# Another order for the first four tiles and for the passage to the row pairs, five of seven low forms on VectorE from tile 23 on, and the last rows in four transfers a half

## The chip, the cores and the metric

One core of one Trainium2 chip runs the program. The metric is the device time of one execution in microseconds, lower is better. Times inside the execution are read from the hardware profile of one such run and count from its first instruction.

## The reference

One layer of a graph network over 8192 nodes with 256 features. `adj` is an 8192 x 8192 matrix of zeros and ones.

```python
h   = relu(layernorm(x))                     # x: 8192 x 256, float32
deg = adj.sum(axis=1, keepdims=True)
x1  = (adj @ h) / deg
out = x + concat([x1, h], axis=1) @ weight + bias     # weight: 512 x 256
```

The kernel uses that (adj @ h / deg) @ W1 is adj @ (h @ W1) / deg: it first makes g = h @ W1 and z = x + h @ W2, and then out = adj @ g / deg + z + bias.

## The kernel before

**First stage, 32 tiles of h.** Tile j is 256 rows of x (two sub-tiles of 128). For each tile:

- VectorE: `norm_stats(j)` (L441 and L444, mean and variance); `norm_scale(g)` (L451 to L460) makes the scale and offset for a group of tiles (groups of one, one, two, then four tiles; group 3 is tiles 4 to 7, group 4 is tiles 8 to 11).
- ScalarE: `sqrt_var(g)` (L344) ahead of `norm_scale(g)`, then `relu(j)` (L352, two instructions).
- TensorE: `transpose_h(j)` (L672, four transposes).
- ScalarE `high_hT(j)` (L359) and VectorE `low_hT(j)` (L465) split the transposed tile into a high and a low fp16 part.
- TensorE: `weigh(j)`, 12 matmuls for g (half 0) and 12 for z (half 1; L686 and L692), into `p_gz[j % 2]`: acc_a for even tiles, acc_b for odd ones. Half 0 of tile j waits for `g_out`, half 1 for `z_done`, both of tile j-2.
- ScalarE `take_g(j)` (L371) copies g out; it waits until the low forms of tile j-3 are done on VectorE (`form_ready`) and on GpSimd (`form_rest`), since `gt` has three buffers. VectorE `make_z(j)` (L472) makes z, which SyncE stores to `out` in HBM.
- GpSimd: `right_sums(j)` (L278, L280, L281), three sums of blocks of g. ScalarE: `high_forms(j)` (L378), the high fp16 half of seven blocks. The low half is `forms[:, j, 0:3]` on VectorE (`low_forms`, L477) and `forms[:, j, 3:7]` on GpSimd (`low_rest`, L271).

Every engine has its order written out by hand as a loop over steps s. In step s, VectorE does make_z(s-1), norm_scale if s is in NORM_AT (s = 1, 5, 9, ... for groups 3, 4, 5, ...), low_hT(s+1), norm_stats by the table STATS_AT, low_forms(s-3). ScalarE does high_hT(s+1), take_g(s-1), high_forms(s-2), relu(s+3), sqrt_var. GpSimd does low_rest(s-3), right_sums(s-1), and in steps 26 to 29 one of the four DMAs (L284) of a block of adj. TensorE does transpose_h(s+1), weigh(s). Ahead of the loop stand tiles 0 and 1 and part of 2 and 3.

**Second stage, 32 row pairs.** A pair of 128-row groups of adj is multiplied with g by a seven-product scheme (products M1 to M7 with sums of blocks on both sides). A pair has 4 chunks; a chunk is 7 products of 8 matmuls (L702). VectorE makes the left blocks: `blocks(p, c, r, m)` (stream transposes L515, L519) and `left_sum(p, c, i)` (L527, L531, L535). The accumulators lie in the same PSUM banks as `p_gz`: M1 and M2 in acc_a[:, 0], M6 and M4 in acc_a[:, 1], M7 in acc_b[:, 0], M5 in acc_b[:, 1], M3 in acc_c. So chunk (0, 0) may write acc_a when tile 30 is out of it, and acc_b when tile 31 is:

```python
pe.wait_ge(g_out, NQ - 1); pe.wait_ge(z_done, NQ - 1)   # ahead of M1, M2
pe.wait_ge(g_out, NQ);     pe.wait_ge(z_done, NQ)       # ahead of M5
```

ScalarE empties the accumulators once a pair (L408), GpSimd `combine` and VectorE `finish` make the rows, and SyncE sends them (L224) and loads z for the next (L219). The last pair has orders of its own (`last_chunks` on TensorE, `finish_last` on VectorE), and SyncE sends its rows in two transfers of 128 partitions (L248), each when its half `res[:, m]` is ready.

## Time and profile before

| what | before |
|---|---|
| median of 3 runs | 913.28 us (912.98 to 913.3) |
| the profiled execution | 913.09 us, its span 911.4 us |
| TensorE busy | 888.2 us (97%), 8066 matmuls |
| VectorE busy | 814.8 us (89%) |
| GpSimd busy | 483.5 us (53%) |
| ScalarE busy | 173.4 us (19%) |
| mean granted TensorE clock | 0.997 |
| first matmul, last matmul | 7.78 us, 904.79 us |

The span runs from the first to the last instruction; 1.69 us of the execution's time lie outside it. Busy shares are averages over the two stages, of which the first takes some 115 us. Matmuls overlap, so the time from start to start (about 0.109 us in a chunk) is shorter than the time shown for one of them.

### The profile page before, as it was taken

How to read it: one execution, taken by the hardware profiler on the slowest of the kernel's cores; microseconds unless marked ns; L12 is line 12 of the kernel's file. 1: busy time of each engine (PE TensorE's matmuls, PEld its weight loads, DVE VectorE, ACT ScalarE, POOL GpSimd, SP SyncE). 2: the span in 40 equal slices, each digit the busy share in tenths (PEclk: the TensorE clock that was granted, in tenths of full speed). 3: DMA queues.
4: the chain of work that ended last, by engine and by line, in shares of the span. 5: the costliest groups of instructions: out<-in, count | busy, mean ns of one | idle time of the engine just before them, and what ended most of it. 6: DMA issues, size and time to landing. Idle time of an engine off the chain costs nothing.

```text
span 911.4 us, 20994 instructions
## 1 busy us (share of the span) xinstructions
PE 888.2 (97%) x8066; PEld 790.1 (87%) x8066; DVE 814.8 (89%) x1074; ACT 173.4 (19%) x331; POOL 483.5 (53%) x613
## 2 busy tenths in 40 slices
PE   4999989999999999999999999999999999999997
PEld 3999868888888888888888888888888888888886
DVE  7999999899988989888888888889899888889996
ACT  4999711111111110001111111111100001111110
POOL 1999974554445455455555544444554555554430
PEclk9999999999999999999999999999999999999999
DMA  8854779999999999999999999999999999999921
GB/s 228 225 170 125 146 154 211 221 220 219 193 180 195 202 192 191 191 189 190 199 200 193 191 191 190 179 196 199 196 191 190 190 188 198 201 194 193 187 63 35
DMA packets 93536, 168.78 MB, mean 185 GB/s; under 512 B 10312, under 2 KB 11976, under 8 KB 93512
## 3 DMA queue, kind: packets, MB, share of 16 engines
q0 software_dynamic: 69632, 134.23, 81.1%
q1 hardware_dynamic: 23448, 33.84, 13.0%
q10 hardware_dynamic: 432, 0.39, 0.1%
q8 instruction: 14, 0.23, 0.1%
q14 instruction: 10, 0.08, 0.0%
HBM read 285.87 MB, written 16.78 MB: 332 GB/s over the span
## 4 chain that ended last, share of the span: by engine, by line
PE 94%; DVE 4%; DMA 0%; ACT 0%; issue 0%; SPq 0%; DVEq 0%
PE acc_a L702 49%; PE acc_b L702 25%; PE acc_c L702 12%; PE acc_a L686 3%; PE acc_b L686 2%; PE acc_a L692 1%; PE p_t L672 1%; PE acc_b L692 1%; DVE forms L477 1%; DVE stats L441 1%; DVE ring L465 0%; DVE stage L472 0%; DMA stage<-in_x_dram 0%; DVE mv L444 0%; DVE ring L531 0%
## 5 line engine op out<-in xcount | busy, mean ns | idle before, releaser
L702 PE MATMUL acc_a<-forms,ring 128*128 128x256 f16 x4096 | 489.5, 273 | 0.3 <-ACT work L371 0.3
L702 PEld LDWEIGHTS acc_a<-forms,ring 128*128 128x128 f16 x4096 | 400.2, 98 | 49.6 <-ACT work L371 0.6
L284 POOL DMA_DIRECT2D stage<-in_adj_dram x256 | 149.1, 584 | 250.4 <-DVE ring L519 217.1
L702 PE MATMUL acc_b<-forms,ring 128*128 128x257 f16 (+1 forms) x2048 | 266.6, 273 | 3.4 <-DVE stage L472 3.4
L702 PEld LDWEIGHTS acc_b<-forms,ring 128*128 128x128 f16 x2048 | 200.1, 98 | 28.1 <-issue 3.7
L519 DVE STREAM_TRANSPOSE ring<-stage 128x1024 uint32<-128x1024 uint32 x128 | 156.1, 1220 | 40.8 <-PE acc_c L702 40.5
L408 ACT ACTIVATE work<-acc_a 128x512 f32<-128x512 f32 x64 | 38.3, 599 | 670.3 <-PE acc_a L702 670.3
L531 DVE TENSOR_TENSOR ring<-ring 128x2048 f16<-128x2048 f16 x128 | 159.7, 1248 | 4.3
L515 DVE STREAM_TRANSPOSE ring<-stage 128x1024 uint32<-128x1024 uint32 x128 | 158.4, 1237 | 0.1
L702 PE MATMUL acc_c<-forms,ring 128*128 128x257 f16 x1024 | 133.7, 273 | 0.0
L535 DVE TENSOR_TENSOR ring<-ring 128x1024 f16<-128x1024 f16 x128 | 111.4, 870 | 4.4
L299 POOL TENSOR_TENSOR work<-work,biasb 128x512 f32<-128x512 f32 x32 | 42.8, 1338 | 135.4 <-DMA work<-out_dram 135.3
L702 PEld LDWEIGHTS acc_c<-forms,ring 128*128 128x128 f16 x1024 | 99.4, 97 | 13.2
L527 DVE TENSOR_TENSOR ring<-ring 128x1024 f16<-128x1024 f16 x128 | 94.3, 737 | 4.3
L186 POOL TENSOR_TENSOR work<-work 128x896 f32<-128x896 f32 x31 | 65.4, 2108 | 5.2 <-ACT work L408 4.8
L191 POOL TENSOR_TENSOR work<-work 128x256 f32<-128x256 f32 x31 | 43.7, 1410 | 2.4
L271 POOL TENSOR_TENSOR forms<-work,forms 128x512 f16<-128x512 f32 x32 | 37.7, 1178 | 0.0
L352 ACT ACTIVATE ring<-stage,work 128x256 f32<-128x256 f32 x64 | 34.7, 596 | 2.6 <-DVE work L460 2.6
L686 PE MATMUL acc_a<-ring 128*128 128x256 f16 x256 | 34.0, 277 | 1.0 <-DVE ring L465 1.0
L686 PE MATMUL acc_b<-ring 128*128 128x256 f16 x256 | 33.2, 273 | 0.6 <-DVE ring L465 0.6
L672 PE MATMUL p_t<-work,ring 128*128 128x128 f32 x128 | 20.3, 283 | 11.6 <-ACT ring L352 11.6
L378 ACT ACTIVATE forms<-work 128x896 f16<-128x896 f32 x32 | 30.5, 952 | 5.4 <-POOL work L281 5.4
(71 smaller groups left out, 521.4 us busy)
## 6 DMA issues: line engine op xcount, KB each, us to landing
stage<-in_adj_dram POOLq DMA_DIRECT2D x256, 512.0 KB, 8.9
out_dram<-stage SPq DMA_DIRECT2D x64, 128.0 KB, 2.1
work<-out_dram SPq DMA_DIRECT2D x128, 64.0 KB, 3.2
out_dram<-work SPq DMA_DIRECT2D x124, 64.0 KB
stage<-in_x_dram SPq DMA_DIRECT2D x60, 128.0 KB, 2.8
stage<-in_x_dram SPq DMA_DIRECT2D x6, 64.0 KB, 3.0
ring<-in_L_gnn_weight_dram SPq DMA_DIRECT2D x2, 128.0 KB, 3.1
ring<-in_L_gnn_weight_dram ACTq DMA_DIRECT2D x1, 256.0 KB, 3.3
```

The source lines that it names most:

```text
L186: step(1, eng.tensor_tensor(pc[:, :, 0:H], pc[:, :, 0:H], pc[:, :, H:2 * H], ALU.add))
L191: step(5, eng.tensor_tensor(cb[:, 1:4:2], cb[:, 4:6], pc[:, M5:M5 + 1, 0:H].broadcast_to([P, 2, H]), ALU.subtract))
L284: pool.dma_start(stage[K * q:K * q + K, slot], adj_v[p, y, q]).then_inc(staged[slot], 16)
L299: pool.tensor_tensor(zt[:, :, :], zt[:, :, :], biasb[:, :].rearrange("p (a f) -> p a f", a=1).broadcast_to([P, 2, FO]), ALU.add)\
L408: nc.scalar.activation(dst, src, ACT.Copy).then_inc(evac, 1)
L515: nc.vector.transpose(ring_u[:, b, A11:A12 + 1], stage_u[:, slot, 0, :, :, w:w + CW])\
L519: nc.vector.transpose(ring_u[:, b, A21:A22 + 1], stage_u[:, slot, 1, :, :, w:w + CW])\
L527: nc.vector.tensor_tensor(ring[:, b, S1], ring[:, b, A21], ring[:, b, A22], ALU.add)\
L531: nc.vector.tensor_tensor(ring[:, b, S3:S2 + 1:S2 - S3], ring[:, b, A11:S1 + 1:S1 - A11], ring[:, b, A21:A11 + 1:A11 - A21], ALU.subtract) ...
L535: nc.vector.tensor_tensor(ring[:, b, S4], ring[:, b, A12], ring[:, b, S2], ALU.subtract)\
L686: nc.tensor.matmul(out[:, u], hT[:, j % 2, a, u, c, :], wparts[:, 0, c, cols], start=(u == 0 and c == 0 and a == 0), stop=False, skip_grou ...
L702: last = nc.tensor.matmul(acc[to], ring_e[:, b, left, w, :, e], forms[:, 2 * (8 * y + w0 + w) + e, right, 0:width], start=(fresh and c == ...
```

## The change

- **First tiles.** On VectorE norm_stats(4) to (7) stay where they are, but low_hT(2) comes ahead of norm_scale(3) and make_z(0); low_hT(3) and make_z(1) follow, and norm_stats(8) and (9) move to step 3, (10) and (11) to step 4. On ScalarE relu(3), high_hT(2) and take_g(0) come ahead of sqrt_var(3), and take_g(1) ahead of relu(4). On TensorE half 0 of weigh(1) comes ahead of transpose_h(2), half 1 behind it.
- **Passage.** On VectorE left_sum(0, 0, 0) moves to step 30, one more ahead of make_z(31), and the transposes of chunk (0, 1) and low_forms(29) to (31) go behind make_z(31). On TensorE the product M4 of chunk (0, 0) comes ahead of the wait for tile 31. On GpSimd load_next(1, 1, 1) comes ahead of the waits for all forms.
- **Low forms.** From tile 23 on VectorE makes five low blocks and GpSimd two; up to tile 22 they make three and four as before.
- **Last pair.** TensorE makes M4 and M6 ahead of M5; the evacuation and the sums follow that order. Each half of the last rows goes in four transfers of 32 partitions, two from SyncE and two from ScalarE.

```diff
...
     GB = 3
-    DB = 3
+    LATE = 23
     STATS, RELU, TRANS, EVAC, TOP, REST = 7, 3, 1, -1, -2, -3
...
     NORM_AT = {j0 - 3: g for g, (j0, j1) in enumerate(GROUPS) if j0 >= 4}
-    STATS_AT = {0: (4, 5, 6, 7), 1: (8,), 2: (9,), 3: (10,), 4: (11,), **{j - STATS: (j,) for j in range(12, NQ)}}
+    STATS_AT = {3: (8, 9), 4: (10, 11), **{j - STATS: (j,) for j in range(12, NQ)}}
     LOAD_AT = 26
...
         sent = sem("sent")
+        def split_at(j):
+
+            return 5 if j >= LATE else 3
+
         def after(eng, s, v):
...
                 sp.wait_ge(fin_done, 2 * NP - 1 + m)
-                sp.dma_start(row_v[NP - 1].rearrange("g k (m f) -> g k m f", m=2)[:, :, m], res[:, m]).then_inc(sent, 16)
-            sp.wait_ge(sent, 16 * Q * (NP - 1) + 32)
+                for g in range(2):
+                    sp.dma_start(row_v[NP - 1, g].rearrange("k (m f) -> k m f", m=2)[:, m], res[K * g:K * g + K, m])\
+                      .then_inc(sent, 16)
+            sp.wait_ge(sent, 16 * Q * (NP + 1))
         @block.gpsimd
...
                 pool.wait_ge(form_high, j + 1)
-                pool.tensor_tensor(forms[:, j, DB:7, H:2 * H], gt[:, j % GB, DB + 1:8], forms[:, j, DB:7, 0:H],
+                d = split_at(j)
+                pool.tensor_tensor(forms[:, j, d:7, H:2 * H], gt[:, j % GB, d + 1:8], forms[:, j, d:7, 0:H],
                                    ALU.subtract).then_inc(form_rest, 1)
...
             load(1, 0, 2)
+            load_next(1, 1, 1)
             pool.wait_ge(bias_in, 16)
...
             def pair(p, r):
-                load_next(p + 1, 1, r + 1)
                 if not isinstance(p, int) or p > 0:
+                    load_next(p + 1, 1, r + 1)
                     combine(pool, p - 1)
...
             relu(2)
-            for s in STEPS:
-                if 0 < s and s + TRANS < NQ:
+            relu(3)
+            high_hT(2)
+            take_g(0)
+            sqrt_var(3)
+            high_hT(3)
+            take_g(1)
+            relu(4)
+            high_forms(0)
+            relu(5)
+            for s in range(3, NQ - TOP):
+                if s + TRANS < NQ:
                     high_hT(s + TRANS)
...
                 take(acc_done, p * 3 + 2, pc[:, M6:M4 + 1:M4 - M6, 0:256], acc_a[:, 1].rearrange("p (s f) -> p s f", s=2))
-                if not isinstance(p, int) or p < NP - 1:
-                    take(acc_done, p * 3 + 3, pc[:, M7, 0:256], acc[M7])
+                take(acc_done, p * 3 + 3, pc[:, M7, 0:256], acc[M7])
                 take(used_b, p * CHUNKS + CHUNKS, pc[:, M3], acc[M3])
+
+            def last_pair():
+
+                p = NP - 1
+                act.wait_ge(combined, p)
+                take(used_a, p * CHUNKS + CHUNKS, pc[:, M1:M2 + 1, 0:256], acc_a[:, 0].rearrange("p (s f) -> p s f", s=2))
+                take(acc_done, p * 3 + 1, pc[:, M6:M4 + 1:M4 - M6, 0:256], acc_a[:, 1].rearrange("p (s f) -> p s f", s=2))
+                take(acc_done, p * 3 + 2, pc[:, M5], acc[M5])
+                take(used_b, p * CHUNKS + CHUNKS, pc[:, M3], acc[M3])
+                for m in range(2):
+                    act.wait_ge(fin_done, 2 * p + 1 + m)
+                    for g in range(2, Q):
+                        act.dma_start(row_v[p, g].rearrange("k (m f) -> k m f", m=2)[:, m], res[K * g:K * g + K, m])\
+                           .then_inc(sent, 16)
             pair(0)
...
                 pair(p)
-            pair(NP - 1)
+            last_pair()
         @block.vector
...
                 dve.wait_ge(form_high, j + 1)
-                nc.vector.tensor_tensor(forms[:, j, 0:DB, H:2 * H], gt[:, j % GB, 1:DB + 1], forms[:, j, 0:DB, 0:H],
+                d = split_at(j)
+                nc.vector.tensor_tensor(forms[:, j, 0:d, H:2 * H], gt[:, j % GB, 1:d + 1], forms[:, j, 0:d, 0:H],
                                         ALU.subtract).then_inc(form_ready, 1)
...
             norm_scale(2)
-            for s in STEPS:
-                if 0 <= s + EVAC < NQ:
-                    make_z(s + EVAC)
+            for j in range(4, 8):
+                norm_stats(j)
+            low_hT(2)
+            norm_scale(3)
+            make_z(0)
+            low_hT(3)
+            make_z(1)
+            for s in range(3, NQ):
+                make_z(s + EVAC)
                 if s in NORM_AT:
                     norm_scale(NORM_AT[s])
-                if 0 < s and s + TRANS < NQ:
+                if s + TRANS < NQ:
                     low_hT(s + TRANS)
...
                     blocks(0, 0, 0, FILL_AT.index(s))
-                if s == NQ:
-                    blocks(0, 1, 0, 0)
-                    blocks(0, 1, 0, 1)
-                if s > NQ:
-                    left_sum(0, 1, s - NQ - 1)
-                if 0 <= s + REST < NQ:
-                    low_forms(s + REST)
-                if s == NQ - 1:
-                    for i in range(3):
-                        left_sum(0, 0, i)
-            left_sum(0, 1, 2)
+                low_forms(s + REST)
+                if s == NQ - 2:
+                    left_sum(0, 0, 0)
+            left_sum(0, 0, 1)
+            make_z(NQ - 1)
+            left_sum(0, 0, 2)
+            chunk(0, 1, 0)
+            for j in range(NQ + REST, NQ):
+                low_forms(j)
             def finish_last():
...
                 nc.vector.tensor_tensor(cb[:, 0], pc[:, M1, 0:H], pc[:, M2, 0:H], ALU.add)
-                step(2, joined(2, slice(M5, M5 + 1)))
-                step(3, nc.vector.tensor_scalar(deg[:, 1:2], pc[:, M5, 256:257], dscale[:, 0:1], None, ALU.mult))
+                step(2, joined(2, slice(M6, M4 + 1, M4 - M6)))
+                step(3, nc.vector.tensor_tensor(cb[:, 4], pc[:, M1, 0:H], pc[:, M6, 0:H], ALU.add))
+                step(4, joined(3, slice(M5, M5 + 1)))
+                step(5, nc.vector.tensor_scalar(deg[:, 1:2], pc[:, M5, 256:257], dscale[:, 0:1], None, ALU.mult))
                 nc.vector.reciprocal(rdeg[:, 1:2], deg[:, 1:2]).then_inc(rdeg_ready, 1)
-                step(4, joined(3, slice(M6, M4 + 1, M4 - M6)))
-                step(5, nc.vector.tensor_tensor(cb[:, 4], pc[:, M1, 0:H], pc[:, M6, 0:H], ALU.add))
                 nc.vector.tensor_tensor(cb[:, 1:4:2], cb[:, 4:5].broadcast_to([P, 2, H]),
...
                 last.then_inc(hT_done, 1)
-            def weigh(j):
+            def weigh(j, halves=(0, 1)):
                 pe.wait_ge(hT_ready, j + 1)
-                for i, taken in enumerate((g_out, z_done)):
+                for i in halves:
+                    taken = (g_out, z_done)[i]
                     after(pe, taken, j - 1)
...
                 product(c, A12, B21, M2, False).then_inc(used_a, 1)
+                if isinstance(p, int) and p == 0:
+                    pe.wait_ge(blocks_ready, n + 1)
+                    product(c, A22, T4, M4, True)
                 if isinstance(p, int) and p == 0 and first:
...
                 free(3)
-                product(c, A22, T4, M4, True)
+                if not isinstance(p, int) or p > 0:
+                    product(c, A22, T4, M4, True)
                 pe.wait_ge(s23_ready, n + 1)
...
                     product(c, A12, B21, M2, False).then_inc(used_a, 1)
-                pe.wait_ge(s1_ready, n + 3)
-                product(2, S1, T1, M5, True)
-                pe.wait_ge(s1_ready, n + 4)
-                product(3, S1, T1, M5, True).then_inc(acc_done, 1)
                 for c in (2, 3):
+                    pe.wait_ge(blocks_ready, n + c + 1)
                     product(c, A22, T4, M4, True)
...
                 product(3, S2, T2, M6, False).then_inc(acc_done, 1)
+                product(2, S1, T1, M5, True)
+                product(3, S1, T1, M5, True).then_inc(acc_done, 1)
                 for c in (2, 3):
...
             nc.tensor.matmul(p_max[:, 0:P], ones, spread, start=True, stop=True).then_inc(wmax_all, 1)
-            for j in range(NQ):
+            transpose_h(1)
+            weigh(0)
+            weigh(1, (0,))
+            transpose_h(2)
+            weigh(1, (1,))
+            for j in range(2, NQ):
                 if j + TRANS < NQ:
                     transpose_h(j + TRANS)
-                if j >= 0:
-                    weigh(j)
+                weigh(j)
             pe.wait_ge(g_out, NQ - 1)
...
```

## Rows read from the trace of the kernel before

**Rows 1.** Waits of TensorE up to 145 us: total us, times, longest us.

```profile
PE acc_b L702 <- DVE stage L472: 3.4, 1, 3.4
```

**Rows 2.** Windows: us, PE, PEld, DVE, ACT, POOL busy, PEclk, DMA share, GB/s.

```profile
22.77:35.00 12.23, 12.23 (x112) 11.15 (x113) 11.58 (x37) 12.06 (x22) 10.96 (x17) 1.00 0.92 235
```

**Rows 3.** Timeline of the first tiles: start us, us, engine, line, operation.

```profile
18.10 0.66 PE L672 MATMUL p_t<-work,ring 128*128 128x128 f32 x4 [1.71 <-ACT ring L352]
...
20.54 0.72 DVE L472 SCALAR_TENSOR_TENSOR stage<-acc_a,unscale,stage 128x512 f32<-128x512 f32 x1
...
22.03 0.68 DVE L465 TENSOR_TENSOR ring<-p_t,ring 128x512 f16<-128x512 f32 x1
...
22.15 1.09 ACT L352 ACTIVATE ring<-stage,work 128x256 f32<-128x256 f32 x2 [0.22 <-DVE work L460]
...
22.77 1.05 PE L686 MATMUL acc_a<-ring 128*128 128x256 f16 x8 [0.96 <-DVE ring L465]
...
24.11 0.94 ACT L378 ACTIVATE forms<-work 128x896 f16<-128x896 f32 x1
...
26.04 0.60 ACT L359 ACTIVATE ring<-p_t 128x512 f16<-128x512 f32 x1
...
27.28 0.75 DVE L441 BATCH_NORM_STATS2 stats<-stage 128x6 f32<-128x256 f32 x2
...
28.23 0.66 DVE L477 TENSOR_TENSOR forms<-work,forms 128x384 f16<-128x384 f32 x1
...
31.87 0.74 DVE L472 SCALAR_TENSOR_TENSOR stage<-acc_a,unscale,stage 128x512 f32<-128x512 f32 x1
...
32.53 0.20 DVE L451 RECIPROCAL acc_c<-work 128x8 f32<-128x8 f32 x1
...
33.38 0.68 DVE L465 TENSOR_TENSOR ring<-p_t,ring 128x512 f16<-128x512 f32 x1
```

**Rows 4.** Timeline of GpSimd among the first tiles.

```profile
22.02 0.73 POOL L278 TENSOR_TENSOR work<-work 128x256 f32<-128x256 f32 x1 [6.85 <-ACT work L371]
...
23.36 0.46 POOL L281 TENSOR_TENSOR work<-work 128x128 f32<-128x128 f32 x1
```

**Rows 5.** Timeline, VectorE's low forms beside GpSimd.

```profile
34.93 0.61 DVE L477 TENSOR_TENSOR forms<-work,forms 128x384 f16<-128x384 f32 x1
...
100.64 2.46 DVE L477 TENSOR_TENSOR forms<-work,forms 128x384 f16<-128x384 f32 x1
...
100.86 1.14 POOL L271 TENSOR_TENSOR forms<-work,forms 128x512 f16<-128x512 f32 x1
...
101.94 0.73 POOL L278 TENSOR_TENSOR work<-work 128x256 f32<-128x256 f32 x1
```

**Rows 6.** Timeline of the passage to the row pairs.

```profile
114.81 1.91 PE L702 MATMUL acc_a<-forms,ring 128*128 128x256 f16 x16 [0.30 <-ACT work L371]
...
115.23 1.61 DVE L527 TENSOR_TENSOR ring<-ring 128x1024 f16<-128x1024 f16 x1
...
119.29 0.74 DVE L472 SCALAR_TENSOR_TENSOR stage<-acc_b,unscale,stage 128x512 f32<-128x512 f32 x1
...
120.13 1.49 PE L702 MATMUL acc_b<-forms,ring 128*128 128x257 f16 x8 [3.42 <-DVE stage L472]
...
126.18 1.91 PE L702 MATMUL acc_a<-forms,ring 128*128 128x256 f16 x16
```

**Rows 7.** A window behind the passage's wait, columns as in rows 2.

```profile
121.30:122.50 1.20, 1.20 (x8) 0.80 (x7) 1.20 (x2) 0.00 (x0) 1.04 (x4) 0.50 0.95 251
```

**Rows 8.** Timeline of the end: SyncE issues the second half.

```profile
906.60 0.54 SPq L248 DMA_DIRECT2D out_dram<-work  x1
```

**Rows 9.** SyncE's wait at the end: total us, times, longest us.

```profile
SPq L64 <- DMA out_dram<-work: 3.9, 1, 3.9
```

**Rows 10.** One line's issues (L213): from issue to landing.

```profile
DMA to landing us min/median/max: 1.9/2.1/8.1
```

**Rows 11.** A window of the end, columns as in rows 2.

```profile
908.00:909.00 1.00, 0.00 (x0) 0.00 (x0) 0.00 (x0) 0.00 (x0) 0.00 (x0) 1.00 0.27 84
```

## The prediction

> **What bounds the kernel now.** I read the page first: TensorE is busy 97% of the span, so time can only come from matmuls that start earlier. The waits of TensorE come next: one long wait lies between the stages, 3.4 us, and it ends with make_z(31) on VectorE [rows 1]. The windows say whether the first stage has gaps: from weigh(2) on, four tiles take 12.23 us with TensorE busy all of it, 3.06 a tile [rows 2]. The timeline then gives the orders at the three places that the change touches: the first tiles [rows 3, 4], VectorE beside GpSimd [rows 5], the passage and the end [rows 6, 8]. The windows behind the passage's wait show the granted clock [rows 7]. The row pairs themselves (some 780 us) run from matmul to matmul, and the change leaves them alone.
>
> **First tiles: an early lead that VectorE takes back.** Before, weigh(2) starts at 22.77, released by low_hT(2) at 22.03; ahead of that VectorE makes z(0) at 20.54 and then stands by for norm_scale(3) [rows 3]. After, low_hT(2) takes the place of z(0): 20.54, with 0.70 to the matmul as before, weigh(2) at 21.3, 1.5 us early. norm_scale(3) starts when it did (it hangs on the four norm_stats), z(0) ends at 22.8. Half 1 of weigh(2), due 12 matmuls later at 22.6, waits 0.2 for it.
>
> What is late next is low_hT(6), since it stands behind all the VectorE work of steps 1 to 5, and that work is the same as before. So I add up VectorE's new idle time. Pitches from start to start: make_z 0.66 (31.87 to 32.53), norm_scale 0.85 (32.53 to 33.38), norm_stats 0.95 (27.28 to 28.23) [rows 3], low_hT 0.60, low_forms 0.43 when alone (in rows 5 it ends at 103.10, and the GpSimd instruction that it waited for at 102.67).
>
> - z(1) ends near 23.95, z(2) runs 24.3 to 24.95. low_hT(4) needs high_hT(4), and ScalarE has relu(4) (from 22.15 in both, as it hangs on norm_scale(3); pitch 1.0), high_forms(0) and relu(5) (together 1.93, 24.11 to 26.04) ahead of it: high_hT(4) runs from 25.1, low_hT(4) from 25.7. VectorE idles 0.75 here. Before, norm_stats(8) and (9) filled this time.
> - norm_stats(8) and (9) bring low_forms(0) to 28.2. GpSimd got g of tile 2 at 26.2; right_sums takes 1.80 (22.02 to 23.82 [rows 4]), so it is done at 28.05 and low_rest(1) starts, 1.14 long (L271 in rows 5). An operation of VectorE with two inputs in SBUF waits for GpSimd's, as in rows 5: low_forms(0) waits to 29.1, 0.9 of idle time. take_g(3) needs it, so GpSimd's next sums come late as well, and low_forms(1) meets low_rest(2) in the same way, some 0.5.
> - Idle in all some 2.5 us, against some 0.8 before (two waits of 0.2 for ScalarE, two of 0.2 within low forms, the rest single tenths). low_hT(6) starts at 33.38 + 1.7 = 35.1, and weigh(6) at 35.8. Before it started at 22.77 + 4 x 3.06 = 35.0, with 0.9 to spare behind low_hT(6). So TensorE is not ahead but 0.8 late, and it keeps this to the end of the stage, where VectorE has some 0.4 a step to catch up.
>
> The meeting hangs on 0.2 us: if low_forms(0) comes just ahead of low_rest(1), both waits fall away, and low_hT(6) comes at 33.7, weigh(6) at 34.4 or later. Bounds: 1.5 gained (the lead holds), 2 lost (one more such meeting). I take a loss of 0.7.
>
> The Trainium skill (SBUF — State Buffer, section "SBUF: two separate sides") calls the shared ports an exclusive lock that goes to whichever instruction starts first, for the whole instruction. In rows 5 the low form of 100.64 started ahead of L271 (100.86) and still ended behind L278, while that of 34.93 went ahead of the next L271; the trace agrees on the lock, not always on the order. By the rule alone a low form waits for one instruction at most, 1.1 us, and low_forms(28) and the sum behind it in the passage wait 0.5 less: 908.4.
>
> **Tiles 23 to 31.** low_forms grows from 0.43 to 5/3 of it, 0.72; low_rest falls from 1.14 to between 0.57 (half) and 0.73 (L278, as wide, rows 5). Here GpSimd's step is 3.65 us because of a 0.6 us DMA issue and 0.13 of gap, more than TensorE's 3.06, and VectorE runs in step with it, since each low form gets through only behind L278. The new step is 3.65 - 0.5 + 0.3 = 3.45 for steps 26 to 29. That saves 0.8 in all; weigh(31), which before came 0.3 late, comes on time. Otherwise VectorE's longer low form is hidden: its norm_stats, 0.95 a step, have ended by step 25. Without that cover it would cost 0.3 a tile.
>
> **Passage.** I keep the clock of before here (shift of the first tiles left out). weigh(31) ends at 114.1. left_sum(0, 0, 0) now stands in step 30 ahead of z(30), which the first product needs: low_forms(27) ends near 113.5 (behind the same L278), the sum takes 0.7 to 1.6 [115.23 in rows 6], z(30) ends near 115.3. So chunk (0, 0) starts at 115.4, 0.6 later than the 114.81 of before. Three products without a wait (M1, M2 and now M4, 0.87 each) last to 118.0. VectorE meanwhile does low_forms(28) (0.72 and a wait of 0.5), one sum (1.22 and a wait of 0.7), z(31) (0.66): done at 119.1 to 119.5, against 120.03. TensorE waits 1.2 instead of 3.4, then the last four products take 3.5: chunk (0, 1) starts at 122.9. Before, at 126.18 [rows 6]. Gain 3.3.
>
> Half of it is the clock. Behind the wait before, TensorE is granted half its clock for a while (0.50 in the window of rows 7, that is 1.2 of 2.4 GHz): the five products from 120.13 to 126.18 take 6.05 instead of 5 x 0.875 = 4.4. In the first tiles TensorE stood idle for 1.7 us ahead of 18.10 [rows 3] and the four transposes behind it took 0.66, no longer than later ones, so waits of 1.3 and 1.2 should not bring the clock down. What moved behind z(31), the two transposes, three sums and low_forms(29) to (31), is 2.4 + 2.6 + 2.2 = 7.2, to 126.9; chunk (0, 1) meets each of them in time, and chunk (0, 2), due at 129.0, needs the transposes that end its first half at 128.1. It lies under products with under 1 us to spare: without that cover each us late is a us lost. Bounds: 5.9 gained (no wait at all: 114.1 + 6.13 = 120.2), 0.9 (M4 alone moves, z(31) no earlier, the clock falls as before). GpSimd issues load_next(1, 1, 1), four DMAs in 2.3, earlier and with nothing behind it that anyone waits for; I cost it at nothing.
>
> **End.** The matmuls are the same; M6 and M4 now leave ahead of M5, so the sums behind the last evacuation are a little shorter. I take nothing (bounds 0 and 0.3 gained). The transfers matter: the second half is issued at 906.60 [rows 8], and SyncE waits 3.9 behind the issue [rows 9], to 911.0, so 4.4 from issue to landing. Stores of 32 partitions (L213, four times the bytes of a new piece) land 2.1 after their issue, 1.9 at best [rows 10]. SyncE issues two pieces, the second behind the first, one issue being 0.54 [rows 8]: 906.60 + 0.54 + 2.1 = 909.25. ScalarE issues its two at the same time. Gain 1.75; bounds 2.5 (1.9 to land, no second issue in the way), and 0.5 lost, the issue alone.
>
> By the Trainium skill (DMA: Bandwidth & Descriptors, "How many engines (k)") a transfer is cut by its slowest dimension, which is 4 for the transfer of before and 32 now, so 16 engines work instead of 4. The trace of before agrees, with a DMA share of 0.27 at the end [rows 11]. By it alone the 3.1 us that 0.26 MB took at 84 GB/s would shrink to 0.8, and the gain be 1.8 with the extra issue: the same term within its error.
>
> **Sum.** Span 911.4 + 0.7 - 3.3 - 1.75 = 907.05; with the 1.69 outside the span 908.7. That execution took 913.09, the median is 0.19 above it: 908.9.
>
> **Rivals.**
>
> - *The lead holds.* low_forms(0) slips in ahead of low_rest(1); the first tiles gain 0.3 to 1.4 instead of losing 0.7: 906.8 to 907.9. For it: 0.2 us decides. Against: the 0.75 of idle time does not hang on it.
> - *The passage saves little.* The sums and the longer low forms meet GpSimd's sums each time (before, L527 took 1.61 against 0.69 alone), z(31) is no earlier and the clock falls again: gain 0.9, 911.3.
> - *The last transfers don't get faster*, because what counts is the traffic's last write and not the number of engines: 910.7.
> - *Slower: a loop of waits.* low_forms(j) waits for low_rest, take_g(j+3) for low_forms(j) (0.6), right_sums(j+3) for it (1.80), then low_rest again (1.14) and the low form (0.43): 4.0 a tile against 3.06. If VectorE comes back just behind right_sums every time, from tile 5 on, each tile costs 0.9. Five and a half tiles eat the gain of 5.05 left without the first tiles' loss, and from 8 on the kernel is slower by over 0.2%; held for 20 tiles it takes 927. Against: VectorE's own way back is 2.2 us (make_z, low_hT, norm_stats), within 0.2 of the 2.0 after which a gap is there, so such a loop is unstable.
>
> **Chances.** The forecast 0.55 (its own range 907.9 to 909.9), the lead holds 0.21, little from the passage 0.09, slow transfers 0.09, the loop 0.06, half of it within 0.2%. 0.2%, 1.8 us, is about what a measurement of this kernel can tell from no change. Faster 0.92, same 0.05, slower 0.03. The range takes in all but the loop and the far ends: 906.4 to 911.0.
>
> **What would show it.** First tiles: weigh(2) near 21.3, but weigh(6) at 35.8 with TensorE waiting for low_hT(6); a wait of low_forms(0) of some 0.9 beside L271. Tiles 26 to 29: low forms of 0.7 to 2.2 us, GpSimd steps of 3.45. Passage: waits of 1.3 and 1.2 in place of 3.4, no window at 0.50, chunk (0, 1) 3.3 earlier against weigh(31). End: 2.6 from SyncE's last wait to the landing instead of 4.4. Wrong would make it a TensorE wait in steps 9, 13 or 17, a chunk (0, 2) that waits for its transposes, or a first-tile lead that holds.

## The result and the profile after

The changed kernel takes 908.15 us in the median of 6 runs, the one before 913.13 beside it: ratio 0.9945, 95% interval 0.9933 to 0.9958. The forecast was 908.9. One of the six executions took 2420.78 us, for a reason that no trace shows; the ratio leaves it out, and the median of the other five is 908.01. The profiled execution took 908.42 us, its span is 906.7 (before 911.4); the page has TensorE busy 98%. In the traces of kernels with the new order of the first tiles, weigh(2) starts anywhere between 20.57 and 21.44, so a few tenths of a microsecond between two traces mean nothing.

The waits of TensorE up to 145 us (total us, times, longest) answer to [rows 1]: the 3.4 us for make_z(31) are gone. In their place stand 1.1 us for ScalarE's take_g(31) (L379). Among the tiles TensorE now waits 2.3 us for low_hT (L495), 1.7 of it in one piece; before it was 1.6 (1.0 ahead of weigh(2), 0.6 ahead of weigh(31)).

```profile
PE acc_a L722 <- DVE ring L495: 2.0, 2, 1.7
...
PE acc_b L738 <- ACT work L379: 1.1, 1, 1.1
...
PE acc_b L722 <- DVE ring L495: 0.3, 1, 0.3
```

The first tiles in the timeline answer to [rows 3 and 5]: weigh(2) at 21.02, low_hT(4) with 0.47 of idle time ahead of it, low_forms(0) (L508, 1.35 instead of 0.66) held up by low_rest(1) (L278), low_forms(1) in the same way, low_hT(6) at 34.60 and weigh(6) at 35.34, behind a wait of 1.68.

```profile
21.02 1.05 PE L722 MATMUL acc_a<-ring 128*128 128x256 f16 x8 [0.30 <-DVE ring L495]
...
25.29 0.69 DVE L495 TENSOR_TENSOR ring<-p_t,ring 128x512 f16<-128x512 f32 x1 [0.47 <-ACT ring L367]
...
27.57 1.13 POOL L278 TENSOR_TENSOR forms<-work,forms 128x512 f16<-128x512 f32 x1
...
27.76 1.35 DVE L508 TENSOR_TENSOR forms<-work,forms 128x384 f16<-128x384 f32 x1
...
32.15 1.02 DVE L508 TENSOR_TENSOR forms<-work,forms 128x384 f16<-128x384 f32 x1
...
34.60 0.68 DVE L495 TENSOR_TENSOR ring<-p_t,ring 128x512 f16<-128x512 f32 x1
...
35.34 1.05 PE L722 MATMUL acc_a<-ring 128*128 128x256 f16 x8 [1.68 <-DVE ring L495]
```

The passage, answering to [rows 6]: two GpSimd steps 3.45 apart (L278), low_forms(27) (L508) at 112.02, done after 1.05, weigh(31) at 112.16, chunk (0, 0) right behind it from 114.96 on, the three sums of right_sums(29) (L285, L287, L288) stretched beside VectorE's L562, make_z(31) (L502) already from 116.91 on, but high_forms(29) (L386) waiting 3.04 for those sums, take_g(31) (L379) behind it on ScalarE, and only then TensorE, at 118.83. Chunk (0, 1) starts at 122.35.

```profile
105.36 0.67 POOL L278 TENSOR_TENSOR forms<-work,forms 128x256 f16<-128x256 f32 x1
...
108.81 0.66 POOL L278 TENSOR_TENSOR forms<-work,forms 128x256 f16<-128x256 f32 x1
...
112.02 1.05 DVE L508 TENSOR_TENSOR forms<-work,forms 128x640 f16<-128x640 f32 x1
...
112.16 1.05 PE L722 MATMUL acc_b<-ring 128*128 128x256 f16 x8 [0.33 <-DVE ring L495]
...
113.55 1.23 POOL L285 TENSOR_TENSOR work<-work 128x256 f32<-128x256 f32 x1
...
114.86 1.05 POOL L287 TENSOR_TENSOR work<-work 128x128 f32<-128x128 f32 x1
...
114.96 2.78 PE L738 MATMUL acc_a<-forms,ring 128*128 128x256 f16 x24
...
115.52 1.47 DVE L562 TENSOR_TENSOR ring<-ring 128x2048 f16<-128x2048 f16 x1
...
115.99 1.32 POOL L288 TENSOR_TENSOR work<-work 128x128 f32<-128x128 f32 x1
...
116.91 0.74 DVE L502 SCALAR_TENSOR_TENSOR stage<-acc_b,unscale,stage 128x512 f32<-128x512 f32 x1
...
117.34 0.95 ACT L386 ACTIVATE forms<-work 128x896 f16<-128x896 f32 x1 [3.04 <-POOL work L288]
...
118.19 0.58 ACT L379 ACTIVATE work<-acc_b 128x512 f32<-128x512 f32 x1
...
118.83 1.06 PE L738 MATMUL acc_b<-forms,ring 128*128 128x257 f16 x8 [1.08 <-ACT work L379]
...
122.35 2.78 PE L738 MATMUL acc_a<-forms,ring 128*128 128x256 f16 x24
```

Later GpSimd issues eight transfers of adj from 125.89 on, load(1, 0, 2) and load_next(1, 1, 1). The first transpose of pair 1 (L546) waits 2.77 us for the former, and TensorE then waits too, 0.33 us for its first matmul (its weight load, on the PEld line, 0.61):

```profile
125.89 4.57 POOL L291 DMA_DIRECT2D stage<-in_adj_dram  x8
...
140.11 1.25 DVE L546 STREAM_TRANSPOSE ring<-stage 128x1024 uint32<-128x1024 uint32 x1 [2.77 <-DMA stage<-in_adj_dram]
...
141.41 1.64 PEld L738 LDWEIGHTS acc_a<-forms,ring 128*128 128x128 f16 x16 [0.61 <-DVE ring L546]
```

Two windows (columns as in rows 2) answer to [rows 7 and 11]: the clock stands at 1.00 behind the passage's wait, and at the end the DMA share is 0.50 instead of 0.27.

```profile
120.00:122.00 2.00, 2.00 (x20) 1.79 (x19) 1.94 (x2) 0.95 (x1) 1.92 (x4) 1.00 0.40 121
...
904.00:905.00 1.00, 0.00 (x0) 0.00 (x0) 0.00 (x0) 0.00 (x0) 0.00 (x0) 1.00 0.50 142
```

At the end, answering to [rows 8 and 9], VectorE's last two instructions run from 903.00 to 904.00 and SyncE waits 1.5 us instead of 3.9:

```profile
903.00 1.00 DVE L655 SCALAR_TENSOR_TENSOR work<-acc_b,rdeg,work 128x256 f32<-128x256 f32 x2
```

```profile
SPq L64 <- DMA out_dram<-work: 1.5, 1, 1.5
```

**Where the 4.7 us of span went.** The start of chunk (0, 1) moved from 126.18 to 122.35, 3.83 earlier. From there on the even distance of chunks is 6.13; the first two pairs lose 1.56 against it (0.18, 0.61, 0.65, 0.12 at chunks (0, 2), (1, 0), (1, 2), (1, 3)), which leaves 2.27; before, they lost nothing. From TensorE's last matmul to VectorE's end 0.30 are gained (VectorE's end moved from 906.57 to 904.00, which is 2.57, and 2.27 of it are counted already), from there to the end of the span 2.13 (4.83 to 2.70). Sum: 3.83 - 1.56 + 0.30 + 2.13 = 4.70.

### The profile page after: what moved, and what is told of

The parts are those of the page before. It is cut to its first block, busy times and chain, and to the rows that moved or that the text cites. A ratio compares the mean times of both kernels' runs of the same rounds, so it can differ in the third digit from the quotient of the medians.

```text
span 906.7 us, 21001 instructions
## 1 busy us (share of the span) xinstructions
PE 889.0 (98%) x8066; PEld 788.8 (87%) x8066; DVE 812.6 (90%) x1074; ACT 173.2 (19%) x331; POOL 482.9 (53%) x613
## 4 chain that ended last, share of the span: by engine, by line
PE 83%; POOL 9%; DVE 3%; DMA 2%; issue 1%; ACT 1%; ACTq 0%; DVEq 0%; POOLq 0%
PE acc_a L738 47%; PE acc_b L738 23%; PE acc_c L738 12%; POOL forms L278 3%; POOL work L285 2%; POOL work L287 2%; POOL work L288 2%; DMA stage<-in_adj_dram 1%; PE acc_a L722 1%; DVE stats L471 0%; POOL stage L291 0%; DVE ring L546 0%; DVE ring L550 0%; DMA stage<-in_x_dram 0%; DVE ring L558 0%
## 5 line engine op out<-in xcount | busy, mean ns | idle before, releaser
L562 DVE TENSOR_TENSOR ring<-ring 128x2048 f16<-128x2048 f16 x128 | 159.3, 1245 | 4.3
L546 DVE STREAM_TRANSPOSE ring<-stage 128x1024 uint32<-128x1024 uint32 x128 | 158.4, 1237 | 2.8 <-DMA stage<-in_adj_dram 2.8
L566 DVE TENSOR_TENSOR ring<-ring 128x1024 f16<-128x1024 f16 x128 | 109.6, 856 | 4.4
L558 DVE TENSOR_TENSOR ring<-ring 128x1024 f16<-128x1024 f16 x128 | 93.8, 733 | 4.4
L195 POOL TENSOR_TENSOR work<-work 128x256 f32<-128x256 f32 x31 | 40.3, 1299 | 2.4
L278 POOL TENSOR_TENSOR forms<-work,forms 128x512 f16<-128x512 f32 (+1 forms) x32 | 33.5, 1046 | 0.2
L386 ACT ACTIVATE forms<-work 128x896 f16<-128x896 f32 x32 | 30.3, 948 | 8.5 <-POOL work L288 7.6
L722 PEld LDWEIGHTS acc_a<-ring 128*128 128x128 f16 x256 | 25.0, 101 | 7.0 <-DVE ring L495 2.5
```

The costliest lines, as they stand in the source:

```text
L195: step(5, eng.tensor_tensor(cb[:, 1:4:2], cb[:, 4:6], pc[:, M5:M5 + 1, 0:H].broadcast_to([P, 2, H]), ALU.subtract))
L278: pool.tensor_tensor(forms[:, j, d:7, H:2 * H], gt[:, j % GB, d + 1:8], forms[:, j, d:7, 0:H], ALU.subtract).then_inc(form_rest, 1)
L546: nc.vector.transpose(ring_u[:, b, A11:A12 + 1], stage_u[:, slot, 0, :, :, w:w + CW])\
L558: nc.vector.tensor_tensor(ring[:, b, S1], ring[:, b, A21], ring[:, b, A22], ALU.add)\
L562: nc.vector.tensor_tensor(ring[:, b, S3:S2 + 1:S2 - S3], ring[:, b, A11:S1 + 1:S1 - A11], ring[:, b, A21:A11 + 1:A11 - A21], ALU.subtract) ...
L566: nc.vector.tensor_tensor(ring[:, b, S4], ring[:, b, A12], ring[:, b, S2], ALU.subtract)\
```

## The experiments

Twelve programs ran in three groups of four, each beside the kernel before on the same chip (its medians 912.70, 912.76 and 912.62). One of them, again, is the changed kernel itself. Edits are against the changed kernel unless said otherwise, and shortened: several calls stand in one line. The intervals reach 0.9 to 1.5 us to each side, so where two of these programs are less than that apart, their times alone do not part them.

| run | median us | ratio to before, 95% interval | span of its profile |
|---|---|---|---|
| u_first | 906.07 | 0.9928 (0.9911 to 0.9944) | 903.9 |
| u_tail | 910.29 | 0.9973 (0.9962 to 0.9983) | 907.8 |
| tail64 | 913.49 | 1.0010 (1.0001 to 1.0020) | 911.6 |
| u_late | 910.32 | 0.9977 (0.9966 to 0.9988) | 908.5 |
| early | 907.42 | 0.9944 (0.9928 to 0.9961) | 905.0 |
| u_pass | 909.54 | 0.9963 (0.9949 to 0.9977) | 908.8 |
| only_first | 914.79 | 1.0022 (1.0011 to 1.0033) | 913.1 |
| fill_b | 905.62 | 0.9922 (0.9905 to 0.9938) | 903.7 |
| again | 908.36 | 0.9958 (0.9945 to 0.9972) | 905.9 |
| u_ldn | 908.47 | 0.9959 (0.9946 to 0.9973) | 906.4 |
| u_first_early | 904.52 | 0.9917 (0.9904 to 0.9931) | 904.9 |
| fill_a | 905.81 | 0.9930 (0.9917 to 0.9944) | 903.7 |

### The first tiles: u_first and only_first

```diff
-# steps 3 and 4: norm_stats(8), (9); (10), (11)                                  # VectorE
+# steps 3 and 4: norm_stats(10); (11)
-norm_stats(4..7); low_hT(2); norm_scale(3); make_z(0); low_hT(3); make_z(1)      # VectorE
+norm_stats(4..7); make_z(0); norm_scale(3); low_hT(2); norm_stats(8); make_z(1); low_hT(3); norm_stats(9)
-relu(3); high_hT(2); take_g(0); sqrt_var(3); high_hT(3); take_g(1); relu(4)      # ScalarE
+relu(3); sqrt_var(3); high_hT(2); take_g(0); relu(4); high_hT(3); take_g(1)
-weigh(0); weigh(1, (0,)); transpose_h(2); weigh(1, (1,))                         # TensorE
+weigh(0); transpose_h(2); weigh(1)
```

> The changed kernel with the first four tiles in the order of before on VectorE, ScalarE and TensorE; all else changed. My theory: the new order is a small loss, since low_hT(6) comes late behind VectorE's idle time (weigh(6) 0.34 later than before in the changed kernel's trace, later tiles 0.5 to 0.6). So this kernel takes 0.3 to 0.6 us less than the changed one, 907.4 to 907.7, with weigh(6) back at 35.0 and no wait of TensorE in front of it. Rival: the lead at weigh(2) is worth something, and without it the kernel takes 0.5 to 1.5 us more, 908.5 to 909.5.

Measured: 906.07, some 2 us under the changed kernel (1.6 by the ratios, whose intervals overlap a little), where 0.3 to 0.6 was expected. TensorE waits for low_hT nowhere behind weigh(2), chunk (0, 0) starts at 113.97 (114.96 in the changed kernel), its wait inside is 0.49, and the pairs lose 0.30 instead of 1.56. So of the 2.8 us between the two spans 1.0 has come up by chunk (0, 0), 0.6 more by chunk (0, 1), and 1.3 in the first pairs.

The opposite edit to the kernel before, the new order alone:

> The kernel before with the new order of the first four tiles alone. Undoing that order in the changed kernel gave 2.1 us by the medians, more than the 0.5 at weigh(7). Theory: the order costs 0.5 to 1 us by itself in the first stage (weigh(6) 0.3 to 0.6 late, a few tenths more until tile 31), and the rest of the 2.1 was its effect on the new passage, where waits are short; here, with the old passage, the cost is 0.5 to 1.3 and the time 913.4 to 914.4. Rival: the order gains here, as weigh(2) comes 1.5 us earlier: 911.5 to 912.7.

Measured: 914.79, slower than before by 0.22% (0.11 to 0.33). The direction is that of the theory, the size lies above its range. Its timeline shows the cost growing: weigh(6) waits 1.67 and is 0.60 late (35.61, before 35.01), weigh(29) is 0.94 late (106.25, before 105.31), and the last two tiles add 0.74: weigh(31) starts at 113.39 (111.71 before) behind a wait of 0.84, chunk (0, 0) at 116.48 (114.81 before):

```profile
113.39 1.05 PE L703 MATMUL acc_b<-ring 128*128 128x256 f16 x8 [0.84 <-DVE ring L474]
...
116.48 1.91 PE L719 MATMUL acc_a<-forms,ring 128*128 128x256 f16 x16 [0.29 <-ACT work L371]
```

### Filling the idle time: fill_b and fill_a

```diff
-STATS_AT = {3: (8, 9), 4: (10, 11), ...
+STATS_AT = {4: (11,), ...
 make_z(1)
+norm_stats(8); norm_stats(9)
 for s in range(3, NQ): ...
     low_forms(s + REST)
+    if s == 3: norm_stats(10)
```

> The changed kernel with VectorE's idle time of the first tiles filled: norm_stats(8) and (9) between make_z(1) and make_z(2), norm_stats(10) behind low_forms(0), (11) in step 4; load(1, 0, 2) early as in the run of that name. Theory: VectorE's idle time, 0.3 + 0.5 for z(2) and high_hT(4), and the meeting of low_forms(0) with low_rest(1), 0.9, make low_hT(6) late. Filled, low_hT(6) ends at 32.9 to 34.0 instead of 35.3, weigh(6) starts at 33.5 to 34.2 and the lead of 1.0 to 1.5 us holds to tile 31: 904.5 to 905.8. Rival: the work moved ahead only moves the meeting with GpSimd, weigh(6) stays behind 34.9: 906.5 or more.

The load of pair 1 is early here too (next section). Measured: 905.62. VectorE has no idle time left between low_hT(4), low_forms(0) (L509, 0.73, not held up by low_rest), low_forms(1) (0.53) and low_hT(6) at 32.89, 1.7 us ahead of the changed kernel's. TensorE doesn't wait ahead of weigh(6), and transpose_h(31) stands at 107.10 against 108.60:

```profile
26.56 0.68 DVE L496 TENSOR_TENSOR ring<-p_t,ring 128x512 f16<-128x512 f32 x1
...
27.16 0.73 DVE L509 TENSOR_TENSOR forms<-work,forms 128x384 f16<-128x384 f32 x1
...
30.93 0.53 DVE L509 TENSOR_TENSOR forms<-work,forms 128x384 f16<-128x384 f32 x1
...
32.89 0.68 DVE L496 TENSOR_TENSOR ring<-p_t,ring 128x512 f16<-128x512 f32 x1
```

The smaller edit, with norm_stats(8) alone moved (9 in step 3, 10 and 11 in step 4):

> The changed kernel with only norm_stats(8) moved between make_z(1) and make_z(2), (9) in step 3, (10) and (11) in step 4, and load(1, 0, 2) early. Theory: one norm_stats fills the idle time of step 3 and brings low_forms(0) ahead of low_rest(1), but low_forms(1) still meets low_rest(2) behind two norm_stats: weigh(6) between those of the changed kernel (35.3) and of fill_b (33.9), near 34.3, and the time 905.6 to 906.8. Rival: any work in the idle time is enough, and it equals fill_b, 905.2 to 905.7.

Measured: 905.81, in the theory's range, and within 0.2 of fill_b, so the medians don't part the two. The profile does: low_forms(1) takes 1.49 where it took 0.53 in fill_b, and TensorE waits 0.69 ahead of weigh(6), where it waited 1.68 in the changed kernel and not at all in fill_b. weigh(6) starts at 33.86, no later than in fill_b (33.88), only because this execution's tiles started 0.87 earlier (weigh(2) at 20.57 against 21.44).

### The load of pair 1: early, u_ldn, again, u_first_early

```diff
 for s in STEPS:
+    if s == NQ + 1:
+        for b in range(12, 16):
+            pool.wait_ge(z_sent[b], 16 * Q)
+        load(1, 0, 2)
     if 0 <= s + REST < NQ:
         low_rest(s + REST)
 ...
-for b in range(12, 16):
-    pool.wait_ge(z_sent[b], 16 * Q)
-load(1, 0, 2)
 load_next(1, 1, 1)
```

> The changed kernel, but GpSimd issues load(1, 0, 2), adj for the first half of pair 1, two tiles of forms earlier: ahead of low_rest(30) instead of behind low_rest(31). In the changed kernel's trace it is issued at 125.89, VectorE waits 2.8 us for it at 140.1, and the first two row pairs lose 1.56 us against the even 6.13 a chunk. Theory: the late issue is the cause; issued some 2 us earlier, VectorE waits under 1 us, the first two pairs lose under 0.5 and the kernel takes 906.7 to 907.3 against 908.15. Rival: the load moved ahead behind it, load_next(1, 1, 1), takes its bandwidth, and the loss stays over 1 us.

Measured: issued at 123.31, VectorE's wait shrinks to 0.5 and the first pairs lose 0.18 instead of 1.56; the span is 1.7 shorter (905.0). The times can't show the gain: two of the four runs took 906.69 and 906.76, the other two 908.07 and 908.40, the median, 907.42, has nearly the ratio of the changed kernel, and no trace shows what the two long ones lost. The evidence is in the traces. Among those with the new passage the first pairs lose 1.5 to 1.8 where the load is issued at 125.6 or later (the changed kernel, tail64, u_ldn, u_late), and 0.2 to 0.3 where it is issued at 123.8 or earlier (again, u_tail, early, fill_a, fill_b, u_first). One stands apart, u_first_early, whose chunk (0, 2) waits for something else (below).

```profile
123.31 2.31 POOL L291 DMA_DIRECT2D stage<-in_adj_dram  x4
```

```profile
DVE ring L547 <- DMA stage<-in_adj_dram: 0.5, 1, 0.5
```

The load behind it put back (`load_next(1, 1, 1)` in `pair(0, 0)`):

> The changed kernel with load_next(1, 1, 1) back in pair 0 of GpSimd's program, behind the waits for all forms. Theory: it decides nothing, since the load that comes late is the one ahead of it; within 0.3 us of the changed kernel beside it. Rival A: it takes bandwidth from load(1, 0, 2), and undone the wait of VectorE shrinks and 0.5 to 1.3 us are gained. Rival B: its data is needed by chunk (1, 2), and undone the kernel loses 0.3 to 1.

Measured: 908.47 beside 908.36. VectorE's wait is 1.2 instead of 2.8, but not because the load lands sooner: it is issued at 125.62 and the transpose starts at 139.78, 14.2 us later, as in the changed kernel (125.89 and 140.11). The instruction ahead of the wait (L565, 2.23 instead of 0.69) takes up the difference. The pairs lose nearly the same, 1.52 against 1.56. So load_next(1, 1, 1) takes nothing from the load ahead of it, rival A is not borne out, and the edit decides nothing.

The changed kernel once more:

> The changed kernel once more, beside the runs below on one chip. Its trace before this had a span of 906.7 and a first-pairs loss of 1.56 us, another kernel with the same order up to the last pair (tail64) the same. Theory: the loss is part of the kernel, so 907.8 to 908.5, with load(1, 0, 2) issued near 125.9. Rival: it comes and goes with the moment of that issue, which varies by 2 us between runs, and the time is 906.7 to 907.3 in some of them.

Measured: 907.62 (the profiled execution) to 908.40. This profile has another case of the passage. low_forms(27) takes 2.26 (1.05 in the first trace), and chunk (0, 0) starts later (116.00), behind z(30), done at 115.90 (the profile names take_g(30), but that was done at 115.06). The wait inside is only 0.50 and ends with make_z(31) at 119.18, take_g(31) being done at 117.53. The load is issued earlier (123.84), and the pairs lose 0.30. So the loss is not in every execution: the rival is right on that, though this execution's time, 907.62, is not as low as it said, and the theory's range holds the median:

```profile
112.12 2.26 DVE L508 TENSOR_TENSOR forms<-work,forms 128x640 f16<-128x640 f32 x1
...
116.00 2.78 PE L738 MATMUL acc_a<-forms,ring 128*128 128x256 f16 x24 [0.95 <-ACT work L379]
...
123.84 4.57 POOL L291 DMA_DIRECT2D stage<-in_adj_dram  x8
```

The early load on the order of before:

> The changed kernel with the first four tiles in the order of before and load(1, 0, 2) early. With the order of before alone the load was issued at 121.8 already and the pairs lost 0.3. Theory: the early issue adds nothing here, and the time is that of u_first, 905.6 to 906.2 (1.7 to 2.4 under the changed kernel beside it). Rival: the two gains add, 904.5 to 905.3.

Measured: 904.52, the lowest median of all, 3.8 under the changed kernel beside it and in the rival's range. Whether it is two gains that add is not shown: u_first had only 0.30 to lose in its first pairs, and the ratios of the two (0.9928 and 0.9917) have overlapping intervals. The profiled execution is the slowest of its five (906.62; the others 904.44 to 904.65). Its first pairs lose 0.86, all at chunk (0, 2), where TensorE waits 0.70 for that chunk's transposes (L547), one of the signs that the prediction had named. So its trace doesn't show how the quick ones run; that stays open.

### The passage and the low forms: u_pass and u_late

u_pass puts back the passage of before on every engine:

```diff
-if s == NQ - 2: left_sum(0, 0, 0)
-left_sum(0, 0, 1); make_z(31); left_sum(0, 0, 2); chunk(0, 1, 0); low_forms(29), (30), (31)
+left_sum(0, 0, 0), (0, 0, 1), (0, 0, 2); make_z(31); blocks(0, 1, 0, 0); blocks(0, 1, 0, 1)
+low_forms(29); left_sum(0, 1, 0); low_forms(30); left_sum(0, 1, 1); low_forms(31); left_sum(0, 1, 2)
```

together with M4 behind the wait and load_next(1, 1, 1) in pair 0.

> The changed kernel with the passage of before on all engines: the three sums of chunk (0, 0) ahead of make_z(31), the other work of chunk (0, 1) between the last low forms, M4 of chunk (0, 0) behind the wait, load_next(1, 1, 1) in pair 0. First tiles, low forms and last pair stay changed. Theory: the wait of over 3 us and the halved clock come back, and the time is 3 to 4.5 us above the changed kernel, 911.1 to 912.6. Rival: the passage's gain came from the quicker GpSimd (five low forms on VectorE) alone, and the time stays under 909.5.

Measured: 909.54, 1.2 to 1.4 above the changed kernel: 1.6 below the theory's range and at the rival's bound. Yet what the theory said of the passage is in the trace. The wait is back (3.21 in front of M5), from 120 to 122 us the granted clock is 0.50, and chunk (0, 1) comes at 125.99 against 122.35, 3.6 later. But here the first pairs lose nothing, which gives 1.56 back: 2.1 by the spans. The profiled execution is also the longest of the five (910.51). The shortest, 908.79, has a mean granted clock of 1.000 where the other four have 0.998, so there the clock can hardly have fallen. The edit undoes the order of the sums, the early M4 and the early load_next together, and no run says what each of the first two is worth.

u_late makes three low forms on VectorE throughout:

```diff
-LATE = 23
+LATE = NQ
```

> The changed kernel with three low forms on VectorE and four on GpSimd for every tile, as before. Theory: GpSimd's step in steps 26 to 29 goes back from 3.44 to 3.65 us, weigh(31) waits longer (0.3 becomes 0.6 to 1), and the sums of the passage meet longer instructions of GpSimd: 0.3 to 1.5 us more than the changed kernel, 908.4 to 909.6. Rival: VectorE, which has the long low forms on its path at the passage, gains what GpSimd loses, and the time is the same within 0.2 us.

Measured: 910.32, 2.0 to 2.2 above the changed kernel, more than expected. GpSimd's step is 3.65 again. From weigh(29) to weigh(31) it takes 7.18 us (105.73 to 112.91) instead of 6.18 (105.98 to 112.16). weigh(31) waits 0.86 and chunk (0, 0) 1.16, to start at 116.86:

```profile
112.91 1.05 PE L722 MATMUL acc_b<-ring 128*128 128x256 f16 x8 [0.86 <-DVE ring L495]
...
116.86 2.78 PE L738 MATMUL acc_a<-forms,ring 128*128 128x256 f16 x24 [1.16 <-ACT work L379]
```

### The last rows: u_tail and tail64

u_tail puts back the one transfer a half:

```diff
-for g in range(2):
-    sp.dma_start(row_v[NP - 1, g].rearrange("k (m f) -> k m f", m=2)[:, m], res[K * g:K * g + K, m])
+sp.dma_start(row_v[NP - 1].rearrange("g k (m f) -> g k m f", m=2)[:, :, m], res[:, m])
```

and drops ScalarE's two.

> The changed kernel with each half of the last rows in one transfer of 128 partitions from SyncE, as before; all else changed. Theory: the transfers are worth 2.1 us (from the last VectorE instruction to the end of the span 2.7 in the changed kernel, 4.8 in the one before), so 910.1 to 910.4. Rival: the end is set by the last write alone and the 2.1 come from elsewhere: under 0.5 more than the changed kernel.

Measured: 910.29, 2.1 more than the changed kernel's 908.15, as expected (1.9 more than again's 908.36). In its trace SyncE waits 4.1 us at the end.

tail64 sends two transfers of 64 partitions, `[0:2, :, m]` of the same view from SyncE and `[2:4, :, m]` from ScalarE.

> The changed kernel with each half of the last rows in two transfers of 64 partitions, one from SyncE and one from ScalarE, the outer dimension of each being 2. Theory A, the outer dimension sets how many DMA engines work: 2 engines a transfer, so if both use the same ones the traffic takes some 6 us and the kernel 912 to 914; if they use different ones it is as with the transfers of before, 910.3. Theory B, the number and size of the transfers set it: between four transfers and one, 908.2 to 910.3, nearer the middle (909.2).

Measured: 913.49, 5.3 above the changed kernel and 0.1% above the one before, whose transfers were twice as large and half as many. SyncE waits 6.9, at a DMA share of 0.14, half of the 0.27 in [rows 11], while the changed kernel's is 0.50. Theory A holds, in its harsher form: 0.14 of sixteen engines is 2.2, so two transfers with an outer dimension of 2 keep about two engines busy between them, and both use the same ones.

```profile
SPq L64 <- DMA out_dram<-work: 6.9, 1, 6.9
```

```profile
908.00:910.00 2.00, 0.00 (x0) 0.00 (x0) 0.00 (x0) 0.00 (x0) 0.00 (x0) 0.50 0.14 48
```

## Why the prediction came out right, point by point

The forecast was 0.75 above the measured time, and it came that near partly by luck. Chunk (0, 1) came 1.2 us earlier than I had summed (3.83 against 3.3 - 0.7 = 2.6), and the first row pairs, which I had put at nothing, lost 1.56. By the spans 4.35 were forecast (2.6 + 1.75) and 4.70 came.

- **First tiles: the steps right, the cost of the order too small.** weigh(2) at 21.02 (forecast 21.3), idle time of 0.32 ahead of z(2) and 0.47 ahead of low_hT(4) (0.35 and 0.75), low_forms(0) and (1) held up by 0.9 and 0.6 (forecast 0.9 and 0.5), low_hT(6) at 34.60 (35.1), weigh(6) at 35.34 (35.8): each step is in the trace. Up to weigh(29) the 0.7 holds: 0.67 late here and 0.94 in only_first. VectorE made up nothing of it on the way. What failed is to let the term end there. An engine that is late meets the last tiles late: in only_first they add 0.74, for 1.7 by the spans and 2.0 by the medians. In the changed kernel the five low forms take that back (next point), but u_first puts the order at some 2 there too, through the passage and the first pairs. The rival "the lead holds" is not what happened; fill_b shows that it holds once VectorE's idle time is filled. Even so the old order with the early load (904.52) is no slower than the filled new one with it (905.62; their intervals overlap), so no run shows that the lead is worth having.
- **Tiles 23 to 31: the step right, its worth right only beside the old order.** GpSimd's steps are 3.45 apart, the number forecast. I let the 0.8 saved count 0.3. From weigh(29) to weigh(31) the kernel before needs 6.40 and the changed one 6.18, which is 0.2 of the 0.3. But with the new order and without the change of low forms it needs 7.2 (7.14 in only_first, 7.18 in u_late), so there it is worth 1.0, and with the passage u_late makes it 2.
- **Passage: gain too small, releaser wrong in one of two traces.** I forecast a wait of 1.3 ahead of chunk (0, 0) and one of 1.2 inside. In the first trace the one ahead is missing, since low_forms(27) went ahead of low_rest(27) (1.05) and did not wait for two GpSimd instructions, as low_forms(26) at 108.59 did (2.25). Counted from weigh(31), chunk (0, 1) comes 4.3 earlier than before, where my 3.3 less the 0.3 of the tiles makes 3.0: the 1.3 of the missing wait. The wait inside is 1.08, and the clock stayed up. But I had it end with make_z(31), which was done at 117.6; TensorE waited until 118.83 for take_g(31), behind high_forms(29) on ScalarE, which waited for right_sums(29) on GpSimd, whose three sums took 3.6 busy. For the same tile they took 1.84 before. Beside them stood the sums that VectorE had moved there; in u_pass, which puts those back, GpSimd's take 2.11 and high_forms(29) hardly waits (0.20). I asked what the moved sums cost VectorE and not whom they hold up. In the second trace (again) both waits are there, 0.95 and 0.50, and each ends with the instruction that I had named, z(30) and z(31).
- **"The row pairs themselves ... the change leaves them alone" failed.** Pair 1 takes its adj from a load that GpSimd issues behind its last low form. TensorE arrives there 3.6 us sooner and the load is issued 0.5 later than before (125.89, 125.40), so its slack is gone and 1.56 are lost. Half of that comes later in pair 1: VectorE, late by then, has an instruction (L566 at 149.49) that takes 3.25 instead of 0.69 beside GpSimd's sums, and chunk (1, 2) waits. In again the same instruction takes 3.25 at 147.45 and TensorE loses nothing. I had costed the load behind it at nothing, rightly (u_ldn), and didn't look at this one. The named sign, a chunk (0, 2) that waits for its transposes, shows faintly as 0.18 here, as 0.30 in again, and as 0.86 in u_first_early.
- **End: right.** 2.13 against 1.75, within the bound of 2.5; the last sums gave 0.30, the bound of the "nothing" that I took, and no run undoes their order alone. The two issues take 0.85 and SyncE's wait behind them 1.5, 2.35 in all against the 2.6 forecast; the pieces landed in 1.6 to 1.8, not 2.1. The rule of the Trainium skill (DMA: Bandwidth & Descriptors, "How many engines (k)") that a transfer's slowest dimension sets the number of engines is what tail64 tests, and the shares 0.27, 0.14 and 0.50 agree with 4 and 2 of 16 engines, and with more than 4 in the new form.

Undone one at a time the four parts are worth, by the medians, -2.1 (first tiles), 1.4 (passage), 2.2 (low forms) and 2.1 (last rows), 3.6 in all, while together they gave 5.0. They act on each other, and a part's worth is that beside the other three.

## What to carry to other kernels

An order that lets the bottleneck engine start sooner is worth what the next shared engine can follow: count the idle time that the new order opens on it, and put queued independent work there (one norm_stats so placed took 1.3 us off the span, fill_a against early, 0.3 of it from an earlier start). Then compare with the old order given the same help, since the lead may be worth nothing at the end. When work is moved to another engine or another moment, ask whose instructions it now stands beside, since the neighbour's slow-down sets the next wait. When a passage gets shorter, look for the loads whose issue was hidden by it.

## What was not expected of the hardware

With each half of the last rows in two stores from two queues, each over an outer dimension of 2, SyncE waited longer at the end than with one store a half over 4 (6.9 against 3.9 to 4.1 us) for the same 256 KB in all. And one program ran its passage in two ways: chunk (0, 0) at 114.96 and at 116.00, with spans of 906.7 and 905.9. In the one low_forms(27) started at 112.02 and took 1.05, in the other it started at 112.12 and took 2.26, behind two GpSimd instructions; the later start of the chunk gave the shorter time, since the load of pair 1 was issued 2 us earlier.
